# Cross-attention: each weighting of a key tile as two halves of the queries with a score between, and a bank of their own for the turned maxima

**Trace summary.** The page is one execution under the profiler, slowest core; times in us unless marked ns, Lnnn a source line. Parts: engine busy times, 40 slices in busy tenths (PEclk is TensorE's granted clock), DMA queues, the critical chain, the costliest instruction groups (busy, mean ns, idle before and its releaser), DMA issues. The chain is left out here.

```text
span 2197.7 us, 31473 instructions
## 1 busy us (share of the span) xinstructions
PE 1947.0 (89%) x11628; PEld 1121.4 (51%) x11628; DVE 1481.3 (67%) x2071; ACT 1197.3 (54%) x2299; POOL 272.1 (12%) x298
## 2 busy tenths in 40 slices
PE   6876999999999868879788599999999998789999
PEld 5742333333333256768577233333333333578888
DVE  4676888888888155456466688888888861754544
ACT  3314777777777722234333077777777775323332
POOL 1020000000000003512460200000000000022322
PEclk9977999999999979999799599999999996899999
DMA  5685444443532040253367823535352502000001
GB/s 205 250 222 148 60 64 63 61 67 56 71 53 44 23 131 27 91 170 95 100 242 235 185 30 54 72 51 78 45 82 42 82 4 63 24 15 29 15 15 39
DMA packets 109081, 187.06 MB, mean 85 GB/s; under 512 B 30018, under 2 KB 75754, under 8 KB 108804
## 3 DMA queue, kind: packets, MB, share of 16 engines
q1 hardware_dynamic: 103668, 168.15, 35.7%
q0 software_dynamic: 5264, 16.91, 2.3%
HBM read 114.41 MB, written 70.07 MB: 84 GB/s over the span
## 5 line engine op out<-in xcount | busy, mean ns | idle before, releaser
L929 DVE TENSOR_REDUCE a_part_max<-a_run 128x2 f32<-128x1024 f32 x768 | 907.8, 1221 | 176.0 <-PE a_run L774 175.6
L901 ACT ACTIVATE a_prob<-a_score 128x512 f32<-128x512 f32 (+1 forms) x1664 | 869.7, 601 | 261.1 <-PE a_score L830 261.0
L830 PE MATMUL a_score<-a_qst,a_kst 50*128 50x512 f32 (+1 forms) x1664 | 606.3, 456 | 55.6 <-DMA a_qst<-a_max_rows 22.0
L830 PEld LDWEIGHTS a_score<-a_qst,a_kst 50*128 50x128 f32 (+1 forms) x1664 | 265.3, 183 | 558.4 <-ACT a_prob L901 486.5
L774 PE MATMUL a_run<-a_kst,a_qst 48*128 48x512 f32 (+1 forms) x2048 | 508.4, 415 | 30.8 <-DVE a_part_max L929 22.4
L811 PE MATMUL a_o_ps<-a_prob,a_va 128*17 128x512 f32 (+1 forms) x3328 | 444.7, 606 | 3.5 <-ACT a_prob L901 1.4
L774 PEld LDWEIGHTS a_run<-a_kst,a_qst 48*128 48x128 f32 x2048 | 246.0, 194 | 102.6 <-DVE a_part_max L929 67.9
L711 POOL TENSOR_TENSOR a_max_cols<-a_neg_max,a_zero 128x16 fp32r<-128x16 f32 x32 | 7.1, 222 | 1102.9 <-DVE a_neg_max L939 1102.9
L1821 DVE TENSOR_TENSOR golden_hidden<-golden_sg,golden_ups 128x512 f32<-128x512 f32 x64 | 43.9, 687 | 126.0 <-PE golden_ups L146 84.7
L1772 ACT ACTIVATE golden_sg<-golden_gps 128x512 f32<-128x512 f32 x64 | 38.3, 598 | 147.8 <-PE golden_gps L146 147.7
L811 PEld LDWEIGHTS a_o_ps<-a_prob,a_va 128*17 128x17 f32 (+1 forms) x3328 | 56.1, 95 | 111.4 <-issue 64.8
(11 more groups left out here) (249 smaller groups left out, 1867.2 us busy)
## 6 DMA issues: line engine op xcount, KB each, us to landing
a_kst<-kparts SPq DMA_DIRECT2D x192, 200.1 KB, 7.5
kparts<-p_parts SPq DMA_DIRECT2D x32, 800.5 KB, 8.0
vals<-p_vst SPq DMA_DIRECT2D x8, 1768.0 KB, 6.0
a_va<-vals SPq DMA_DIRECT2D x32, 442.0 KB, 11.0
a_qst<-qparts SPq DMA_DIRECT2D x192, 64.0 KB, 7.8
cx<-in_ctx SPq DMA_DIRECT2D x6, 1536.0 KB
qparts<-p_parts SPq DMA_DIRECT2D x32, 256.0 KB, 5.0
sorted_in<-so_nothing POOLq DMA_DIRECT2D x1, 5120.0 KB, 28.1
```

The source lines that it names most:

```text
L830: nc.tensor.matmul(bank[0:kn, :], kst[r][at, j // DUO, k0:k0 + kn], qst[r][at, j // DUO, :], start=True, stop=True).then_inc(s_ready, 1)
L901: nc.scalar.activation(prob[(t % 2 if t < KT - 1 else 2) * G + j][0:kn, :], score[(r + t * G + j) % NS][0:kn, :], ACT.Exp, scale=SCALE).th ...
L929: ins = nc.vector.reduce_max(part_max[r][:, at:at + DUO, a], run[n % NRS][:], AX_X)
```

**Timings so far.**

| | before |
|---|---|
| median of 3 runs | 2215.41 us |
| the profiled execution's own time | 2199.52 us |
| its span in the trace | 2197.7 us |
| TensorE matmul busy, share of the span | 1947.0 us, 89% |
| VectorE busy | 1481.3 us, 67% |
| ScalarE busy | 1197.3 us, 54% |
| attention of layer 0, layer 1 (full stretches) | about 200 to 740 us, 1290 to 1820 us |
| granted TensorE clock from 300 to 700 us | 1.00 of 2.4 GHz |
| busy in 300 to 400 us | PE 97.43, DVE 85.05, ACT 77.71 us |

**Reference program.**

```python
# B=4 batches, S=512 queries, 1601 keys, D=256, 16 heads of 16
Q, K, V = split(norm(x) @ Wq), split(ctx @ Wk), split(ctx @ Wv)
scores = einsum('bhqd,bhkd->bhqk', Q, K) / sqrt(16)
attn   = softmax(scores, axis=-1)
out    = einsum('bhqk,bhkd->bhqd', attn, V)
x      = x + merge_heads(out) @ Wo
x      = x + experts(norm(x))
```

**Patch.** Each weighting of a tile is split into two instructions per head of 256 queries; the first half stands after the third score, the second half after the fourth. The turned maxima become an item of their own in the row of the three score banks (53 items per unit instead of 52), so that two scores may go ahead of the copy of the maxima. The last key tile is filled up from 65 to 128 keys with zeros in keys and values, and the value operand of a weighting is 32 columns wide instead of 17 (the next head's columns, or zeros, fill it up).

```diff
+COLUMNS = 32
-                self.keys = sb(st, f"a{l}_kst{r}", [DEPTH, DUOS, NKEY], F32R)
+                self.keys = sb(st, f"a{l}_kst{r}", [DEPTH, DUOS, KT * P], F32R)
-                self.values = sb(st, f"a{l}_va{r}", [P, KT, G, VW])
+                self.values = sb(st, f"a{l}_va{r}", [P, KT * G * VW + COLUMNS - VW])
...
+                TURN = TURN_AT * G
+                def score_bank(u, n, ahead):
+                    return score[(u * (SLOTS + 1) + n + (1 if ahead and n >= TURN else 0)) % NS]
+                def turn_bank(u):
+                    return score[(u * (SLOTS + 1) + TURN) % NS]
...
-                        def weigh(u, r, t):
-                            kn = KTILES[t][1]
+                        def weigh(u, r, t, half):
+                            part = slice(half * S // 2, (half + 1) * S // 2)
                             for j in range(G):
-                                last = nc.tensor.matmul(o_ps[32 * j:32 * j + VW, :], va[r][0:kn, t, j, :],
-                                                        prob[(t % 2 if t < KT - 1 else 2) * G + j][0:kn, :],
-                                                        start=(t == 0), stop=(t == KT - 1), tile_position=(0, 32 * j))
-                            last.then_inc(pv_done, 1)
+                                at = (t * G + j) * VW
+                                last = nc.tensor.matmul(o_ps[COLUMNS * j:COLUMNS * (j + 1), part], va[r][:, at:at + COLUMNS],
+                                                        prob[(t % 2 if t < KT - 1 else 2) * G + j][:, part],
+                                                        start=(t == 0 and half == 0), stop=(t == KT - 1),
+                                                        tile_position=(0, 32 * j), skip_group_check=True)
+                            if half:
+                                last.then_inc(pv_done, 1)
...
-                                    pe.wait_ge(exp_done, u * SLOTS + n + 1)
-                                    if t == TURN_AT and j == 0 and runs:
-                                        turn_max(u + 1, (r + n) % NS)
+                                    if n == TURN and runs:
+                                        pe.wait_ge(exp_done, u * SLOTS + n + 1)
+                                        turn_max(u + 1, turn_bank(u))
+                                    if runs and TURN <= n < TURN + NS - 1:
+                                        pe.wait_ge(exp_done, u * SLOTS + n + 2)
+                                    else:
+                                        pe.wait_ge(exp_done, u * SLOTS + n + 1)
+                                    if runs and n == TURN + NS - 1:
                                         pe.wait_ge(rows_ready, u + 2)
-                                    nc.tensor.matmul(bank[0:kn, :], kst[r][at, j // DUO, k0:k0 + kn], qst[r][at, j // DUO, :],
+                                    nc.tensor.matmul(bank[:], kst[r][at, j // DUO, k0:k0 + P], qst[r][at, j // DUO, :],
                                                      start=True, stop=True).then_inc(s_ready, 1)
-                                    if j == 2 and t == 0 and behind:
+                                    if j >= 2 and t == 0 and behind:
                                         pe.wait_ge(exp_done, u * SLOTS + NS)
-                                        weigh(u - 1, (r - 1) % RING, KT - 1)
-                                    elif j == 2 and t > 0:
+                                        weigh(u - 1, (r - 1) % RING, KT - 1, j - 2)
+                                    elif j >= 2 and t > 0:
                                         pe.wait_ge(exp_done, u * SLOTS + t * G + NS)
                                         if t == 1:
                                             pe.wait_ge(o_free, u + 1)
-                                        weigh(u, r, t - 1)
+                                        weigh(u, r, t - 1, j - 2)
...
-                                    nc.scalar.activation(prob[(t % 2 if t < KT - 1 else 2) * G + j][0:kn, :],
-                                                         score[(r + t * G + j) % NS][0:kn, :], ACT.Exp, scale=SCALE
+                                    nc.scalar.activation(prob[(t % 2 if t < KT - 1 else 2) * G + j][:],
+                                                         score_bank(u, t * G + j, ahead)[:], ACT.Exp, scale=SCALE
```

More of the change, by code:

```diff
@@ L190, in xattn_moe_kernel @@
             LOADS = (2 * len(PASSES) * DUO + 1) * 16
+            SETS = DUO + 2
             def __init__(self, st, l, r):
-                self.keys = sb(st, f"a{l}_kst{r}", [DEPTH, DUOS, NKEY], F32R)
+                self.keys = sb(st, f"a{l}_kst{r}", [DEPTH, DUOS, KT * P], F32R)
                 self.queries = sb(st, f"a{l}_qst{r}", [DEPTH, DUOS, S], F32R)
-                self.values = sb(st, f"a{l}_va{r}", [P, KT, G, VW])
+                self.values = sb(st, f"a{l}_va{r}", [P, KT * G * VW + COLUMNS - VW])
                 self.loaded, self.l = sem(f"a{l}_loaded{r}"), l
@@ L203, in load, with ones @@
                             duos = one(src, u).rearrange("o (j x d) n -> x d (o j) n", x=DUO, d=HD)
-                            sp.dma_start(plain(dst[at]), duos[x]).then_inc(self.loaded, 16)
-                sp.dma_start(self.values[:].rearrange("p t j d -> p (t j d)"),
+                            sp.dma_start(plain(dst[at, :, 0:duos[x].shape[-1]]), duos[x]).then_inc(self.loaded, 16)
+                sp.dma_start(self.values[:, 0:KT * G * VW],
                              one(vals[self.l], u).rearrange("o p n -> p (o n)")).then_inc(self.loaded, 16)
-            def ones(self, eng, done):
+            def ones(self, pool, eng, done, before):
                 for at in (HALF - 32, P - 32):
-                    eng.memset(plain(self.keys[at:min(at + 32, DEPTH)]), 1.0).then_inc(done, 1)
+                    eng.memset(plain(self.keys[at:min(at + 32, DEPTH), :, 0:NKEY]), 1.0).then_inc(done, 1)
+                pool.wait_ge(done, before + DUO)
+                eng.memset(plain(self.keys[:, :, NKEY:KT * P]), 0.0).then_inc(done, 1)
+                eng.memset(self.values[:, KT * G * VW:], 0.0).then_inc(done, 1)
         class Projections:
@@ L350, in _ @@
                             bring_back(0)
-                        nc.gpsimd.memset(vst[:, :, KT - 1], 1.0).then_inc(last_set, 1)
+                        nc.gpsimd.memset(vst[:, :, KT - 1], 0.0).then_inc(last_set, 1)
                         pool.wait_ge(last_set, 1)
+                        nc.gpsimd.memset(vst[0:KTILES[-1][1], :, KT - 1, :, HD:VW], 1.0).then_inc(last_set, 1)
+                        pool.wait_ge(last_set, 2)
                         nc.gpsimd.memset(vst[:, :, 0:KT - 1].rearrange("p g t j d -> p g (t j) d")[:, :, :, HD:VW], 1.0).then_inc(ones_set, 1)
                         pool.wait_ge(ones_set, 1)
-                        first.ones(nc.gpsimd, ones_set)
+                        first.ones(pool, nc.gpsimd, ones_set, 1)
                         if l:
-                            pool.wait_ge(ones_set, 3)
+                            pool.wait_ge(ones_set, 1 + Quad.SETS)
                             for b in range(1, B):
@@ L392, in _ @@
                         sp.wait_ge(v_out, 16 + 1)
-                        sp.wait_ge(ones_set, 3)
+                        sp.wait_ge(ones_set, 1 + Quad.SETS)
                         first.load(sp, 0)
@@ L690, in attend @@
                 TURN_AT = 10
-                assert (LEAD + NORM_AT) % NRS == TURN_SLOT and MAXES % NRS == 0 and SLOTS % NS == 1
+                assert (LEAD + NORM_AT) % NRS == TURN_SLOT and MAXES % NRS == 0
+                TURN = TURN_AT * G
[3 more added lines that the diff above has]
+                    return score[(u * (SLOTS + 1) + TURN) % NS]
                 LOOPS = (NU - 1) // RING
@@ L701, in _ @@
                         for r in range(1, RING):
-                            quads[r].ones(nc.gpsimd, ones_set)
-                            pool.wait_ge(ones_set, DUO * r)
+                            quads[r].ones(pool, nc.gpsimd, ones_set, Quad.SETS * (r - 1))
+                            pool.wait_ge(ones_set, Quad.SETS * r)
                         nc.gpsimd.memset(zero[:], 0.0).then_inc(zeroed, 1)
@@ L739, in _ @@
                         for r in range(1, RING):
-                            sp.wait_ge(ones_set, DUO * r)
+                            sp.wait_ge(ones_set, Quad.SETS * r)
                             quads[r].load(sp, r)
@@ L793, in turn_max @@
                             for t in range(TT):
-                                last = nc.tensor.transpose(score[bank][0:SHIFT * G, t * P:(t + 1) * P],
+                                last = nc.tensor.transpose(bank[0:SHIFT * G, t * P:(t + 1) * P],
                                                            plain(max_cols[:, t].rearrange("p x s j -> p (x s j)")), ident[:])
@@ L821, in step @@
                             pe.wait_ge(shift_in, (u + 1) * SHIFT * 16)
```

(35 more changed lines are left out.)

**Predicted.** TensorE was to become the bound at 2.68 us per tile, costing 33 us over 13 x 32 tiles, with 12 us back from the own bank: sum 2236 us. The forecast was 2220 us, a little under it, range 2130 to 2280.

**Outcome.** Run time went up by 39.1%.

The changed kernel takes 3082.7 us (median of 4 runs, 3059.36 to 3084.71) against 2210.88 us before (median of 4 runs): a ratio of 1.3909, with a 95% interval of 1.3845 to 1.3972. The profiled execution took 3083.03 us, its span is 3081.2 us.

A forecast was written before the change was run, and what follows sets the result against it.

The forecast's parts named there:

- a half of 256 queries at 0.56 us: In a settled key tile, half a weighting was taken to occupy TensorE 0.56 us before the next score.
- 0.70 us for the rest: In a settled key tile, the other two scores and the maxima runs were put at about 0.70 us.
- the sum for the settled tile: TensorE's work per settled key tile, 0.43 + 0.56 + 0.43 + 0.56 and about 0.70, was put at 2.68 us.
- a net 21: Over all attention tiles: 33 us lost on TensorE's longer tiles, against 12 us regained by the turned maxima's own bank.
- ScalarE's idle 0.53 us per tile: ScalarE's 0.53 us wait per tile for the fourth score should go, that score running after half a weighting.
- the second switch: The added change from score to weighting, ahead of the second half in each tile, put at 0.43 us.
- The own bank of the turned maxima: In the tile where maxima are turned, 3.80 us long, 0.4 us saved, 31 times, giving 12 us back.
- The wider value columns and the full last tile: In the weightings and the last key tile, said to lengthen no stream, so no time was added.
- The faster one: Second switch hides behind running matmuls; tile falls to VectorE's 2.44 us, 2136 us total; faster by over 2%: chance 0.27.
- The slower one: Half a weighting costs 0.70 us, start-up paid per instruction; tile 2.96 us, total about 2350; slower by over 2%: 0.27.

**Why the prediction missed.**

**The main cause.** The split of the weighting with a score between makes a loop in which TensorE's clock, which is low when the attention starts, doesn't rise by itself. The changed kernel runs both attentions at 0.50 of full speed, and a key tile takes 4.74 us instead of 2.60. With the split alone put into the kernel before, the time was 3085.26 us; with everything of the change but the split, it was 2208.25 us, a ratio of 1.0005 to the kernel before (95% interval 0.9968 to 1.0043).

**The step that failed: a half of 256 queries at 0.56 us, and every other term, was taken from rows at the full clock.** The prediction added up a key tile from two halves of a weighting, a score of 0.43 us ahead of each, and 0.70 us for the rest, 2.68 us in all. Its rows of the settled attention were taken at 1.00, and the sum carried that over into a loop of another shape without asking whether it would get there. The halves took 1.01 us, the score between them 0.72. What would have raised the question stood in the same trace: the kernel before, too, begins the first attention at 0.50 (stage 190 to 195 us) and gets to 0.96 only in the next 5 us and to 1.00 behind them, on its own matmuls. The full clock was something that the loop before earned, not a property of the stage. The Trainium skill, "TensorE: Matmul & The Clock Gate" (Part 1), says it in one line, "the default state is throttled, and activity releases the throttle"; the trace agrees for the kernel before, with 0.50 at its start and 1.00 behind it. In the changed kernel the activity that is there doesn't release it: TensorE shows a matmul in flight in 100.00 us of each 100 and stays at 0.50.

**At the clock that it assumed, the sum for the settled tile came out, in part by luck.** With 40 dense matmuls put into the third unit of each layer, the same loop went to 1.00 and stayed there to the end of the layer's attention. Its settled tile then took 2.68 us, the very forecast, and a half took 0.57 us. Two misses of about 0.1 us cancel in it: the score that runs into the first half took 0.32 us instead of 0.43, and the other two scores with the maxima runs 0.80 instead of 0.70. The change is then still no gain: in 400 us at that clock 554 exps were done, where the kernel before did 531 + 46 = 577, so a tile costs 0.12 us more on average, about 48 us over 416 tiles, where the sum had a net 21. An estimate of the changed kernel at the full clock throughout is therefore 2210.88 + 48, about 2260 us, inside the range that was given. By this estimate the rest, about 820 us, is the clock.

**That ScalarE's idle 0.53 us per tile would go: not so, even at the full clock.** It was 0.62 us there. The prediction itself made TensorE the bound; then ScalarE must wait somewhere else for the same time. The fourth score does come earlier, but the first score of the next tile comes later, behind the second half.

**That the second switch costs as much as the first.** It was put at 0.43 us from the score ahead of a half to the half. At the full clock the single score between two halves took 0.42 us, as forecast. The gaps grow with the changes of shape beside them: from one score or maxima run to the next 0.23 us where no half is beside it, 0.34 behind a half, 0.32 ahead of one, 0.42 between two. The Trainium skill, "TensorEngine Tiling (Array Packing)" (Key Properties), says that a change of the tiling mode drains TensorE; these gaps agree. The pieces as such cost nothing: both halves side by side took 1.00 us, the whole weighting 0.99.

**The own bank of the turned maxima: right in the tile, not in the sum.** With the weighting whole, that tile took 3.41 us instead of 3.80, the forecast 0.4 less. A whole unit became only 0.1 us shorter, so that the 12 us of the sum do not show in the time. With the split, at the full clock, nothing was left of the gain: three tiles around the turning took 9.34 us, 1.3 more than three settled ones, and in the kernel before 8.98, 1.2 more. The wider value columns and the full last tile were put at nothing: with them, the own bank and the weighting whole, the other twelve tiles of a unit together took about 0.3 us longer, and which part of the change did that was not taken apart.

**The two rivals.** The faster one, a second switch hidden behind running matmuls, did not occur: 0.42 us at the full clock. The slower one, about 2350 us, got its direction from a start-up paid per piece, and that wasn't the reason: at the full clock a half cost 0.57, not 0.70 us.

What stays open is why this loop in particular doesn't raise the clock. Short pieces side by side (one change of shape per tile) came to 1.00 by themselves, 2217.61 us; two weightings per tile, each of two heads with 512 queries, did too, 2570.45 us; only short pieces with a change of shape around each did not. The first two are from one run each. Whether it is the length of a piece or the number of heads in it that matters was not taken apart, nor what it is in the loop that leaves the clock low.

**What to carry to other kernels.**

Before carrying durations over from a profile, look at the granted clock where the stage begins, not only where it is settled: if the stage starts low and rises on its own matmuls, a change that puts more changes of array shape between shorter matmuls can lose the rise, as here, and with it far more than the gap that it closes (0.53 us sought, 2.14 us lost per tile). If a loop settles at half clock with TensorE shown busy throughout, put a short dense run of matmuls into its middle once, as here 11.5 us of it: it separates "can't hold the clock" from "never gets it". It also took most of the loss back, 2382.15 against 3082.7 us. Put ahead of the loop, where a wait followed, it did not (3111.92 us). And where engines wait for each other in a ring, a wait removed ahead of one engine comes back elsewhere as long as another has more work per round: ScalarE's 0.53 us came back as 0.62.

**What the runs showed of the hardware.**

- Two lasting states for the same instructions: the changed loop ran at 0.50 for over two units and then, behind 11.5 us of dense matmuls, at 1.00 for about 500 us, the same instructions in both stretches.
- The raised clock was lost again at the start of the attention: behind the same dense matmuls, a first tile without weightings and with a wait of 1.3 us for ScalarE was followed by 0.50 within 5 us. Which of the two did it was not taken apart.
- A tile at half the clock is not twice as long: 4.74 against 2.68 us, a factor of 1.77.
